# First microseconds of a four-layer graph kernel: issue order, early transposes, split degree sums, and half rounds of products

### What is the reference?

```python
# layer 0 (first 2048 rows are users, the rest items)
u = par_u[0] * par_u[1] * (diag_u[:, None] * ego_u @ W_u) + ego_u
i = par_i[0] * par_i[1] * (diag_i[:, None] * ego_i @ W_i) + ego_i
e = concatenate([u, i]); h = adj @ (adj.T @ e)
out = layernorm(h) * ln_gamma + ln_beta + res
# layer 1
deg = adj.sum(axis=0) + 1.0; dinv = where(deg > 0, rsqrt(deg), 0.0)
z = dinv[:, None] * (x @ W)
out = relu(dinv[:, None] * (adj.T @ z + z) + b)
# layer 2
out = 1.0 - 0.1 * x - 0.01 * sum(x * (adj @ x), axis=1, keepdims=True)
# layer 3: a row's last up to 100 non-zeros, weighted 0.5 ** (distance from its last)
mask = (adj != 0); rank = cumsum(mask, axis=1); deg = rank[:, -1:]
k = minimum(deg, 100); pos = rank - (deg - k)
out = (mask * where(pos > 0, 0.5 ** (k - pos), 0.0)) @ (x @ weight) + bias
# after each layer: x = layernorm(x + out)
```

### What was edited?

- SyncE loads x block 0, nat groups 0 and 1, x blocks 1 and 2, nat group 2, x blocks 3 and 4, then the other groups, instead of all of x first.
- ScalarE issues only the two halves of `W_u`, runs one tiny copy, and issues the two halves of `W_i`. The factors and the rows of gamma and beta are issued by GpSimd. GpSimd zeroes two off-diagonal parts of `W2` instead of all of it, and ScalarE's weight loads wait for no zeroing.
- VectorE transposes nat groups 0 and 1 before it does anything else, and group b + 1 after it made `e` of block b (from b = 1).
- ScalarE sums 5 of the 8 degree columns of panel 0 in panel 0, and the other 3 after it cleared the accumulator of panel 1.
- In `second_half` of both passes the extra products, but for block 0, are dealt out from round 4 on: two half blocks (half 0 and half 1 of one block) follow each half round of main products.

```diff
--- before.py
+++ after.py
@@ -60,13 +60,15 @@
     TAKE = 8
     TAKE_1 = 4
     BACK_AT = 1
-    EXTRA_AT = [1, 4, 4, 5, 5, 6, 6, 7]
+    FROM = 4
+    EXTRA_HALVES = [(i, h) for i in range(1, JP * XS) for h in range(2)]
     EXTRA = slice(PW, PW + P)
     RW = K * QP
     CW = [BANK, BANK, RW - 2 * BANK]
     NC = len(CW)
     RB = RW // P
     LATE_DEG = 2
+    EARLY_DEG = 5
     assert N == NB * 2 * BANK and NP % 2 == 0 and NP >= 6 and 2 * F == P and RB * Q == K
 
     x_d = x.rearrange("(k p) f -> p k f", p=P)
@@ -145,6 +147,7 @@
         in_beta = sem("in_beta")
         ident_ready = sem("ident_ready")
         made_zero = sem("made_zero")
+        first_zero = sem("first_zero")
         consts = sem("consts")
         nat_in = [sem(f"nat_in{i}") for i in range(NG)]
         mask_in = [sem(f"mask_in{i}") for i in range(NB)]
@@ -293,9 +296,6 @@
                 for h in range(2):
                     sp.dma_start(W2[h * F:(h + 1) * F, i, h * F:(h + 1) * F], w).then_inc(semaphore, 16)
 
-            for b in range(NB):
-                load_x(b)
-
             def load(column, grp):
                 sp.dma_start(nat[:, GK * grp:GK * (grp + 1), :],
                              adj_d[:, GK * grp:GK * (grp + 1), bass.ds(column, PW)]).then_inc(nat_in[grp], 16)
@@ -312,12 +312,19 @@
                 load(column, grp)
 
 
-            for grp in range(NG):
+            load_x(0)
+            load(0, 0)
+            load(0, 1)
+            load_x(1)
+            load_x(2)
+            load(0, 2)
+            load_x(3)
+            load_x(4)
+            for grp in range(3, NG):
                 load(0, grp)
             sp.dma_start(rows[:, 2, :], b1.rearrange("(a n) -> a n", a=1).broadcast_to([P, F])).then_inc(in_late, 16)
             sp.wait_ge(bias_zero, 1)
             sp.dma_start(bias3[0:F, :], b3.rearrange("(n a) -> n a", a=1)).then_inc(in_late, 16)
-            sp.wait_ge(made_zero, 1)
             for i, w in enumerate((W1, W3)):
                 load_weight(2 + i, w, in_late)
             with sp.Fori(0, NP - 1) as p:
@@ -375,12 +382,22 @@
 
         @block.gpsimd
         def _(pool):
-            pool.memset(W2[:, :, :], 0.0).then_inc(made_zero, 1)
+            pool.memset(sm[:, 0, 0:1], 0.0).then_inc(first_zero, 1)
+            pool.wait_ge(first_zero, 1)
+            pool.memset(W2[0:F, :, F:P], 0.0).then_inc(made_zero, 1)
+            pool.wait_ge(made_zero, 1)
+            pool.memset(W2[F:P, :, 0:F], 0.0).then_inc(made_zero, 1)
+            pool.wait_ge(made_zero, 2)
             pool.memset(bias3, 0.0).then_inc(bias_zero, 1)
             pool.memset(ident[:, :], 0.0).then_inc(ident_ready, 1)
             pool.wait_ge(ident_ready, 1)
             pool.affine_select(out=ident[:, :], in_=ident[:, :], compare_op=ALU.not_equal, fill=1.0,
                                base=0, pattern=[[-1, P]], channel_multiplier=1).then_inc(ident_ready, 1)
+            pool.dma_start(dg[0:KU, :], diag_u.rearrange("(k p) -> k p", p=P)).then_inc(in_factors, 16)
+            pool.dma_start(dg[KU:K, :], diag_i.rearrange("(k p) -> k p", p=P)).then_inc(in_factors, 16)
+            for n, v in enumerate((par_u, par_i)):
+                pool.dma_start(par[:, 2 * n:2 * n + 2],
+                               v.rearrange("(a n) -> a n", a=1).broadcast_to([P, 2])).then_inc(in_factors, 16)
             pool.memset(center[:, :], -1.0 / F).then_inc(consts, 1)
             pool.memset(upto[:, :], -STEP).then_inc(consts, 1)
             pool.memset(rest[:, :], -STEP).then_inc(consts, 1)
@@ -405,6 +422,8 @@
 
             pool.wait_ge(consts, 10)
             pool.tensor_tensor(halves[:, :], center[:, 0:F], center[:, F:P], ALU.add).then_inc(halves_ready, 1)
+            for i, v in ((1, beta), (0, gamma)):
+                pool.dma_start(rows[:, i, :], v.rearrange("(a n) -> a n", a=1).broadcast_to([P, F])).then_inc(in_beta, 16)
 
             bc, mean = rows[:, 1, :], sm[:, 5, 0:1]
             pool.wait_ge(in_beta, 16 * 2)
@@ -530,10 +549,10 @@
 
                 return (tv[par_][q * QP:(q + 1) * QP, j, :] if x == q else trep[par_][q * QP:(q + 1) * QP, x, j, :])
 
-            def quad_adds(s, par_, c, first, last_panel):
+            def quad_adds(s, par_, c, first, last_panel, halves_=(0, 1)):
 
                 j, x = divmod(c, XS)
-                for h in range(2):
+                for h in halves_:
                     for q in range(Q):
                         part, k0 = slice(q * QP, (q + 1) * QP), MAIN_K[s]
                         cols = quad[par_][part, c, k0:k0 + MK, :].rearrange("p (c h k) a -> p h c (k a)", h=2, k=XS)
@@ -542,11 +561,11 @@
                                   skip_group_check=True)
                 return last
 
-            def extra_adds(s, par_, blocks, first, last_panel):
+            def extra_adds(s, par_, blocks, first, last_panel, halves_=(0, 1)):
 
                 for c in blocks:
                     j, x = divmod(c, XS)
-                    for h in range(2):
+                    for h in halves_:
                         for q in range(Q):
                             part, k0 = slice(q * QP, (q + 1) * QP), EXTRA_GROUP[s] * KB + XS * h
                             cols = quad[par_][part, c, k0:k0 + XS, :].rearrange("p k a -> p (k a)")
@@ -572,16 +591,17 @@
                 for c in range(C):
                     if c < XS:
                         spread_is_there(s, p, c)
-                    last = quad_adds(s, par_, c, first, False)
-                    if c == BACK_AT:
-                        pe.wait_ge(tacc_clear[s], back_of + 1)
-                    blocks = [i for i in range(C) if EXTRA_AT[i] == c]
-                    if c == EXTRA_AT[1]:
-                        pe.wait_ge(back_clear[s], back_of + 1)
-                    if blocks:
-                        last = extra_adds(s, par_, blocks, first, False)
-                    if c == BACK_AT:
-                        back_turned(s, back_of)
+                    for h in range(2):
+                        last = quad_adds(s, par_, c, first, False, (h,))
+                        if c == BACK_AT and h == 1:
+                            pe.wait_ge(tacc_clear[s], back_of + 1)
+                            last = extra_adds(s, par_, (0,), first, False)
+                            back_turned(s, back_of)
+                        if (c, h) == (FROM, 0):
+                            pe.wait_ge(back_clear[s], back_of + 1)
+                        slot = 2 * ((c - FROM) * 2 + h)
+                        for i, half in (EXTRA_HALVES[slot:slot + 2] if c >= FROM else []):
+                            last = extra_adds(s, par_, (i,), first, False, (half,))
                 last.then_inc(quad_used[s], 1)
 
             def later_panels(s):
@@ -674,6 +694,7 @@
                     last.then_inc(hg_back, 1)
 
             pe.wait_ge(ident_ready, 2)
+            pe.wait_ge(made_zero, 2)
             turn_x(0, 0, 0, xa, bank_of(0))
             for b in range(NB):
                 if b + 1 < NB:
@@ -829,10 +850,10 @@
                                                         tv[par_][x * QP:(x + 1) * QP, :, :], copy)
                     last.then_inc(trep_ready[s][x], 1)
 
-            def degrees(p, par_, n):
+            def degrees(p, par_, lo, hi):
 
                 act.wait_ge(quad_ready[0], (p + 1) * NG)
-                for c in range(n):
+                for c in range(lo, hi):
                     if c >= 2 or not (isinstance(p, int) and p == 0):
                         act.wait_ge(deg_done, p * C + c - 1)
                     slot = spill[:, (c % 2) * RW:(c % 2 + 1) * RW].rearrange("p (k a) -> p k a", k=K)
@@ -846,13 +867,15 @@
                     nc.scalar.activation(turned_gamma, bank_of(0)[:, 0:P], copy).then_inc(turned_g_out, 1)
                 act.wait_ge(tT_ready[0], p + 1)
                 clear_tacc(0)
+                if isinstance(p, int) and p == 1:
+                    degrees(0, 0, EARLY_DEG, C)
                 act.wait_ge(tv_ready[0], p + 1)
                 clear_back(0)
                 if isinstance(p, int) and p == 0:
                     act.wait_ge(centered_g, 1)
                     nc.scalar.activation(centerg[:, :], bank_of(1)[:, 0:P], copy).then_inc(turned_g_out, 1)
                 spread(0, p, par_)
-                degrees(p, par_, n)
+                degrees(p, par_, 0, n)
 
             def extra_out(s):
 
@@ -871,18 +894,14 @@
                         ins = nc.scalar.activation(*main_part(s, lo, q), copy)
                     ins.then_inc(hT_ready[s], 1)
 
-            act.wait_ge(made_zero, 1)
-            for w, semaphore, i in ((W_u, in_Wu, 0), (W_i, in_Wi, 1)):
+            def load_weight(i, w, semaphore):
                 for h in range(2):
                     act.dma_start(W2[h * F:(h + 1) * F, i, h * F:(h + 1) * F], w).then_inc(semaphore, 16)
-                if i == 0:
-                    act.dma_start(dg[0:KU, :], diag_u.rearrange("(k p) -> k p", p=P)).then_inc(in_factors, 16)
```

(30 more changed lines are left out.)

### Where does the old version spend its time?

One profiled execution on the slowest core, in us unless ns is written; L12 is line 12 of the kernel. 1 busy time (PEld: TensorE's weight loads), 2 busy tenths in 40 slices (PEclk: granted clock), 3 DMA queues, 4 the chain that ended last, 5 costly groups with the idle time before them and its releaser, 6 DMA issues.

```text
span 1109.5 us, 42005 instructions
## 1 busy us (share of the span) xinstructions
PE 1060.6 (96%) x16560; PEld 685.2 (62%) x16560; DVE 884.8 (80%) x1494; ACT 653.1 (59%) x1614; POOL 60.4 (5%) x138
## 2 busy tenths in 40 slices
PE   7889999999999978999999999999899999999996
PEld 6565666666666656666666666666555565655654
DVE  4989999999999975477887878787777667667675
ACT  2776778787878743323232332323267778778785
POOL 2000000000000001101010110101011000000000
PEclk9999999999999999999999999999999999999998
DMA  9999999999999606788989898998470495444301
GB/s 273 351 335 318 358 361 361 363 362 362 363 361 366 232 26 192 251 284 258 313 272 309 275 309 281 286 290 277 95 144 1 95 222 114 95 95 95 71 0 24
DMA packets 266954, 261.84 MB, mean 236 GB/s; under 512 B 26220, under 2 KB 266900, under 8 KB 266900
## 3 DMA queue, kind: packets, MB, share of 16 engines
q1 hardware_dynamic: 265936, 260.97, 77.4%
q10 hardware_dynamic: 964, 0.15, 0.1%
HBM read 232.25 MB, written 27.53 MB: 234 GB/s over the span
## 4 chain that ended last, share of the span: by engine, by line
PE 90%; ACT 4%; DVE 3%; issue 2%; ACTq 0%; POOL 0%; DVEq 0%; POOLq 0%
PE ps L498 31%; PE ps L540 25%; PE ps L720 8%; PE ps L751 7%; PE ps L753 7%; PE ps L553 7%; PE ps L491 1%; ACT at L983 1%; PE ps L524 1%; ACT work L839 1%; PE ps L477 1%; PE ps L727 1%; PE ps L664 1%; PE ps L689 0%; ACT ez L794 0%
## 5 line engine op out<-in xcount | busy, mean ns | idle before, releaser
L1079 DVE STREAM_TRANSPOSE at<-nat 128x1024 f32<-128x1024 f32 x380 | 436.8, 1209 | 44.8 <-PE ps L553 42.2
L498 PE MATMUL ps<-nat,ez 128*64 128x256 f32 x3200 | 357.9, 382 | 3.6 <-issue 2.9
L540 PE MATMUL ps<-at,xT 32*64 32x512 f32 x3840 | 336.4, 596 | 1.3 <-issue 1.3
L540 PE MATMUL ps<-at,tv 32*64 32x512 f32 x1280 | 325.0, 596 | 0.0
L498 PEld LDWEIGHTS ps<-nat,ez 128*64 128x64 f32 x3200 | 230.2, 137 | 117.8 <-issue 10.0
L983 ACT ACTIVATE at<-ps 128x512 int16<-128x512 f32 (+1 forms) x480 | 218.1, 528 | 64.5 <-PE ps L753 64.2
L1390 DVE CAST wr<-at 128x512 fp32r<-128x512 bf16 (+1 forms) x480 | 171.0, 387 | 82.3 <-ACT at L983 60.5
L839 ACT ACTIVATE work<-at 128x1280 bf16<-128x1280 f32 x154 | 193.3, 1256 | 0.5
L828 ACT ACTIVATE xT<-tv 32x128 f32<-32x128 f32 x480 | 147.5, 307 | 38.6 <-DVE tv L1242 31.4
L553 PEld LDWEIGHTS ps<-at,xT 32*64 32x64 f32 x3840 | 122.4, 131 | 58.8 <-issue 55.9
L540 PEld LDWEIGHTS ps<-at,xT 32*64 32x64 f32 x3840 | 117.6, 131 | 40.3 <-issue 40.0
(11 more groups left out here) (145 smaller groups left out, 651.8 us busy)
## 6 DMA issues: line engine op xcount, KB each, us to landing
nat<-in_adj SPq DMA_DIRECT2D x390, 512.0 KB, 7.1
mask_t<-hT SPq DMA_DIRECT2D x80, 320.0 KB, 6.9
nat<-mask_t SPq DMA_DIRECT2D x64, 320.0 KB, 6.9
at<-mask_t SPq DMA_DIRECT2D x16, 320.0 KB, 10.2
xa<-in_x SPq DMA_DIRECT2D x5, 256.0 KB, 4.8
ez<-xb SPq DMA_DIRECT2D x16, 80.0 KB, 2.2
out_x<-xa SPq DMA_DIRECT2D x16, 80.0 KB, 2.0
W<-in_L_gnn_W_u ACTq DMA_DIRECT2D x2, 16.0 KB, 3.8
```

The lines of the kernel that those rows point to most:

```text
L498: return mm(tacc[h * F:(h + 1) * F, 0:PW], ez[:, k, :], nat[:, k, :], start=opens, stop=(k >= K - 2), skip_group_check=True)
L540: last = mm(hacc[h * F:(h + 1) * F, q * BANK:(q + 1) * BANK], x_of_quadrant(par_, q, x, j), cols[:, h, :, :], start=(first and c == 0), st ...
L1079: V.transpose(quad[par_][:, :, GK * grp:GK * (grp + 1), :].rearrange("p c k a -> p k c a"), nat[:, GK * grp:GK * (grp + 1), :].rearrange(" ...
```

### What were the times without the change?

| what | value |
|---|---|
| time, median of 3 | 1108.93 us |
| the profiled execution: time, span | 1111.18 us, 1109.5 us |
| PE busy | 1060.6 us (96%) |
| DVE busy | 884.8 us (80%) |
| ACT busy | 653.1 us (59%) |
| POOL busy | 60.4 us (5%) |
| chain of waits that ended last | PE 90%, ACT 4%, DVE 3%, issue 2% |
| main products (L540), busy | 336.4 + 325.0 us |
| extra products (L553), busy | 125.7 + 115.0 us |

### What was expected?

The prediction took TensorE to bound the steady part of both passes, with nothing but products on the chain of waits. Gains of 1.5 + 2.4 + 0.2 = 4.1 us gave 1104.8 us, range 1100 to 1115.

### Did it help?

Slower: a run takes 1.2% more time than it did.

The changed kernel takes 1121.29 us (median of 4 runs, 1120.40 to 1121.63), against 1108.67 us before: ratio 1.0115, 95% interval 1.0101 to 1.0129. It is slower by 12.6 us.

What follows compares the result with a forecast made beforehand.

Steps and rivals of the forecast that it cites:

- Nothing expected from the alternation: Steady part of both passes: alternating main and extra products moves no work and keeps their rate, so no time change.
- The rival, strict program order, at 1192 us: Steady panels: products start strictly in program order, array halves wait, some 2.3 us more per panel; chance about one in four.
- Of the more than 3 us by which ScalarE is free earlier I count 1.5 us: Start: six issues leave ScalarE's queue and its table loads early; 1.5 us gained, as x block 1 is issued fourth.
- With five of ScalarE's eight degree sums first, the clear was to follow the copy, worth 2.4 us: Panel 1's accumulator: after five sums, about 6.3 us, the clear comes at 45.45 + 0.4 instead of 48.3, gaining 2.4 us.
- The prediction's last term: Transposes and transfers of the next panels: they give back some early gain or lose it, taken as 0.2 us more gain.

### Why was the prediction wrong?

The forecast was 1104.8 us, faster by 4.1 us, and the kernel became slower by 12.6 us, to 1121.29. The main cause is the alternation of main and extra products in half rounds. Put alone into the kernel before it gave 1122.28 us against 1109.68 (ratio 1.0116, interval 1.0099 to 1.0133); taken alone out of the changed kernel it left 1108.62 us. It lengthens each panel from 18.03 to 18.39 us. TensorE bounds the steady part of both passes, so nothing there gives that back: 15 unbroken panels in each pass make 30 x 0.36 = 10.8 us. Where the rest of the 12.6 us lies is open: between the two steady parts the profiled changed kernel gains 0.8 us on the profiled kernel before, and loses 1.3 us against its own version without the alternation.

**Nothing expected from the alternation: the step that failed.** The prediction saw that no work moves and that a round of main products (0.86 us) and two extra blocks (0.43 us) followed each other without a gap, and put the term at nothing. It allowed no cost between column halves that run free of each other and products that start strictly in program order. The traces show neither. In the changed kernel TensorE's timeline has this pattern in each round (L559 main, L572 extra):

```profile
243.47 0.59 PE L559 MATMUL ps<-at,xT 32*64 32x512 f32 x1
...
243.92 0.64 PE L559 MATMUL ps<-at,xT 32*64 32x512 f32 x1
...
244.16 0.32 PE L572 MATMUL ps<-at,tv 32*64 32x128 f32 x1
...
244.40 0.62 PE L559 MATMUL ps<-at,xT 32*64 32x512 f32 x4
244.43 0.60 PE L559 MATMUL ps<-at,tv 32*64 32x512 f32 x2
244.45 0.60 PE L559 MATMUL ps<-at,xT 32*64 32x512 f32 x2
...
244.84 0.59 PE L559 MATMUL ps<-at,xT 32*64 32x512 f32 x1
```

At 243.92 a main half round starts alone, beside extra products of the other half; 0.48 us later its second pass and the first pass of the other half start together; 0.44 us later that half's second pass runs on beside extra products, for another 0.45 us (the step from 243.47 to 243.92). The halves are one pass out of step. Three steps make 1.37 us, about 0.07 us more than before. In the kernel before the same three steps were 0.43 us each, 1.29 to 1.30 us in all: two with all eight parts on main products, one with all eight on extra products. The two steps in which one half streams main products and the other extra ones are the ones that are longer. Why they are longer the traces don't show: the sequencer, which has to start sixteen extra records on four parts there, or the reads of the two kinds together. Nor did the prediction see that the new order can't keep the halves in step: in round 4 one extra block stands ahead of the second half's main products, where all seven stood behind them before. Whether the 0.36 us come from this shift within one half or from the order across the halves was not separated.

**The rival, strict program order, at 1192 us: the side was right, the mechanism only in part.** It priced a round at 1.93 us and a panel at 2.3 us more; the round took 1.37 us and the panel 0.36 us more. The eight main records from 244.40 on show it. Four belong to the half round that started at 243.92. The other four are the other half's main products, and in the program eight extra products stand between, four of them for the part of the array that is busy with main products until 244.84. Those four were overtaken. The Trainium skill, page TensorE: Matmul & The Clock Gate, section The mechanism, has matmuls start and end in program order, with no reordering; this trace differs, and by that rule the time would have been the 1192 us. But the reach is short. With both extra half blocks of a half put between, so that eight waiting products would have to be overtaken, the other half's main products started only after the first four of them had, a half round came every 0.94 us, the panel took 20.07 us and the kernel 1178.15 us. That is close to what the rival had priced, though each half of the array still got the products of the kernel before in the same sequence.

**"Of the more than 3 us by which ScalarE is free earlier I count 1.5 us": over-sized.** ScalarE's first eviction did come 3.0 us earlier (5.52 against 8.51). But x block 1, now issued behind two groups of `adj`, kept TensorE waiting 4.03 us until 9.45, and the first panel started at 22.61 us instead of 22.44. The term was zero or less. The prediction named the very transfer and still took half of the gain. The block, issued at 2.49 us with 1 MB of `adj` ahead of it, landed at 9.40 us, and that landing set when TensorE went on.

**With five of ScalarE's eight degree sums first, the clear was to follow the copy, worth 2.4 us: right at its place, kept only in part.** The clear came right behind the copy, and the third panel began 2.1 us earlier (56.65 against 58.76). By the fourth and the fifth panel 1.2 us of it were left. With the alternation taken out the lead was 1.0 us at the third panel (57.72 against 58.69), after TensorE had waited 1.8 us in all for `adj` in the second panel (0.2 us before), and 0.4 us at the fifth. In all three kernels TensorE stands still for 1.6 to 2.1 us ahead of the fourth panel's first product and again ahead of the fifth's, for something that the profile doesn't name. The prediction's last term had expected 0.2 us of further gain there. The new start and the split sums without the alternation took 1108.62 us, 1.1 us less than before with an interval of 0.9976 to 1.0002: a gain of 4 us was not to be had from them.

### What carries over to other kernels?

When parts of TensorE's array run side by side, the order of the program across the parts matters, even where each part's own order is untouched: issue equal work to both column halves back to back, and let few waiting products of one half stand ahead of the other half's next ones (four were passed here, eight were not). A stretch in which the chain of waits holds only products and every round takes its streaming time has nothing to gain from another order, and its least cost is multiplied by the number of panels; change it alone, apart from the start of the kernel. For a first transfer count the bytes issued ahead of it, and take the moment it lands, not the queue that issues it.

### What did the hardware show beyond that?

- TensorE started single-precision products on one column half past waiting ones of the other: past four it did (the changed kernel), past eight it did not (8 extra products between; the next main half round started at 258.11, behind the first four of them at 258.09). Between four and eight nothing was tried.
- Main products of 512 columns on one column half with extra products of 128 columns on the other took 0.45 to 0.48 us a pass, where main products on all eight parts took 0.43 to 0.44 us in the rounds with extra blocks. The granted clock was 1.00, the full 2.4 GHz, from 200 to 300 us in both kernels.
